# A recommender tower on one core: the first four field pairs looked up by TensorE, and the orders of all engines laid out along one timeline

## The chip, the cores and the metric

The kernel runs on one core of a Trainium2 chip. The metric is the device time of one execution in microseconds (us). TensorE (PE in the profile) multiplies, VectorE (DVE) forms products, ScalarE (ACT) copies and sums, GpSimd (POOL) gathers and sums, SyncE (SP) issues loads.

## The reference, cut to what matters

```python
e = stack([tbl_f[ids[:, f]] for f in range(40)], axis=1)      # 2048 x 40 x 64
z = einsum('bpe,bpe->bp', einsum('bpd,pde->bpe', e[:, i], W), e[:, j])  # all 780 pairs i < j
h = concatenate([z, dense_ctx], axis=1)                       # 2048 x 796
h = maximum(h @ W_top1 + b_top1, 0)                           # 512
h = maximum(h @ W_top2 + b_top2, 0)                           # 256
y = h @ W_top3                                                # 1
```

All is float32. Each table has 1000 to 125000 rows of 64 numbers.

## The kernel before

The batch is cut into 4 blocks of 512 samples. Two fields make a *duo* (20 a block), four duos a *quad*. POOL gathers the rows of a duo with 8 indirect DMAs (2 fields, 4 groups of 128 samples; L542) into `rows`, a ring of 12 duos, so three quads. PE turns a duo by four transposes (L588), and ACT copies it from `turn_ps` into `x` (L788), a ring of 24 duos with the dimension on partitions.

A *unit* is a pair of duos' worth of products: two half-array matmuls of 512 columns into one of three slots of `u_ps`, and one DVE multiplication of 128x1024. There are two kinds. A standing unit (kind "F" or "D", 120 a block) holds the weights still and has the embedding dimension on partitions (L620). DVE multiplies it by `x` into `fprod`, a ring of 10 (L748), and PE sums it over partitions with two matmuls against `ones` into `z_ps` (L637), in groups of four units. A moving unit (kind "R", 80 a block) has samples on partitions (L616). DVE multiplies it by the gathered `rows` (L735) into `rprod`, and the sum over the 64 dimensions is made by one of three owners: DVE ("V", one reduction, L755), ACT ("A", 16 activations with an accumulator, L797) or POOL ("P", a *fold* of six additions, L557 and L562). The sums land in `zb`, which PE turns (L654). `MOVED` says how many duos each quad meets as moving units; a quad's rows stay in their ring until its last moving unit is multiplied.

The top layers of a block (L668 to L687) run among the units of the next block, those of the last block at the end.

`plan()` writes out the order by hand-set costs: PE walks `ORDER`, POOL walks `POOL`, and ACT and DVE follow `ORDER` with their sums spread over it by `act_pieces` and by slot counts. Each engine works in its own fixed order and waits on semaphores: DVE on `mains_done` (a unit is multiplied), ACT on `turned` and `prods_done`, PE on `prods_done` three units back, POOL on `turned` and on `prods_done` of a quad's last moving unit before it overwrites rows (L537, L539), SP on `mains_done` before it reloads a weight ring (L491, L497). `P_SHARE` hands 0, 0.2, 0.2 and 0.3 of the moving units of the four blocks to POOL, whose folds stand in `POOL` between the gathers.

```python
                    pool.wait_ge(turned, TURN_AT["duo", old_b, old_n] + 1)
                    if ROWS_USE[old_b, old_n // 4] is not None:
                        pool.wait_ge(prods_done, ROWS_USE[old_b, old_n // 4] + 1)
```

Of the kernel before, what the change touches and what calls it, by code (L numbers as in the profile page):

```python
# [21 lines left out]
ALU = mybir.AluOpType  # L23
# [16 lines left out]
MOVED = [0, 3, 4, 6, 7]  # L40
# [7 lines left out]
FPROD_SLOTS = 10  # L48
# [3 lines left out]
RPROD_SLOTS = {"V": 2, "A": 2, "P": 2}  # L52
SUM_LAG = 3
# [27 lines left out]
ZK = ZF + ZR  # L81
DENSE = 16
# [94 lines left out]
UNIT_COST, SUMS_COST, TURN_COST, LAYER_COST = 9, 38, 8, 33  # L177
GATHER_COST, GATHER_DELAY, FOLD_COST = 50, 30, 32
FIRST_GATHER = 45

LEAD = 5

V_EACH = [1, 0, 0, 0]
A_MOST = 2

MLP_GAP = 8

BREAK = 3
P_SHARE = [0.0, 0.2, 0.2, 0.3]
# [8 lines left out]
def plan():  # L198

    order, pool, owner, units = [], [], {}, []  # L200
    t, pool_t = 0, FIRST_GATHER
    arrived, free_row = {}, {}
    turned, gathered, handed = 0, 0, 0
    left_in_quad = {}
    mlp = []
    unit_at = {}
    last_use = {}
    for b in range(NB):
        for n in range(DUOS):
            uses = [("F", f) for f, (_, m, k) in enumerate(STANDING) if n in (m, k)]  # L210
            uses += [("R", r) for r, (_, c, _) in enumerate(MOVING) if CHUNKS_R[c][1] == n]
            last_use[b, n] = uses
    done = {(b, kind): 0 for b in range(NB) for kind in "FR"}

    def x_free(v):

        if v < X_SLOTS:
            return True
        b, n = divmod(v - X_SLOTS, DUOS)
        return all(i < done[b, kind] for kind, i in last_use[b, n])  # L220

    def rows_free(v):
        if v < ROW_SLOTS:
            return True
        b, n = divmod(v - ROW_SLOTS, DUOS)
        if v - ROW_SLOTS >= turned:
            return False
        last = max([r for r, (_, c, _) in enumerate(MOVING) if CHUNKS_R[c][0] == n // 4], default=-1)
        return done[b, "R"] > last

    def advance():

        nonlocal pool_t, gathered, handed
        while True:
            if handed < len(units) - 3 and units[handed][1] != "R":
                handed += 1
            elif handed < len(units) - 3 and owner.get(handed) != "P" and handed in owner:
                handed += 1
            elif handed < len(units) - 3 and owner.get(handed) == "P":
                pool.append(("sum", handed, 0))  # L240
                pool_t = max(pool_t, t) + FOLD_COST
                handed += 1
            elif gathered < 2 * DUOS * NB and rows_free(gathered // 2) and pool_t <= t + GATHER_COST:
                if gathered // 2 >= ROW_SLOTS:
                    pool_t = max(pool_t, t - UNIT_COST)
                pool.append(("gather", gathered // 2, gathered % 2))
                pool_t += GATHER_COST
                arrived[gathered // 2] = pool_t + GATHER_DELAY
                gathered += 1
            else:  # L250
                return

    def turn():
        nonlocal t, turned
        order.append(("duo", *divmod(turned, DUOS)))
        turned += 1
        t += TURN_COST

    def deal(rest, b):

        to_a = 0
        for i, w in enumerate(rest):
            dealt[b] += P_SHARE[b]
            if dealt[b] >= 1:
                owner[w] = "P"
                dealt[b] -= 1
            elif to_a < A_MOST and (i + 1) * A_MOST >= (to_a + 1) * len(rest) or len(rest) <= A_MOST:
                owner[w] = "A"
                to_a += 1
            else:  # L270
                owner[w] = "V"

    dealt = [0.0] * NB

    def may_turn(by):
        advance()
        return turned < DUOS * NB and turned in arrived and gathered >= 2 * turned + 2 and (
            arrived[turned] <= by) and x_free(turned)

    sums = []  # L280
    window, next_step, since = [], 0, 0
    for b in range(NB):
        f = r = 0
        while f < NF or r < NR:
            base = DUOS * b
            advance()

            ready_f = f < NF and base + STANDING[f][1] < turned
            ready_r = r < NR and base + CHUNKS_R[MOVING[r][1]][1] < turned and (
                arrived.get(base + 4 * CHUNKS_R[MOVING[r][1]][0] + 3, t + 1) <= t)  # L290
            ahead = min(f + 3, NF - 1)
            if f < NF and base + STANDING[ahead][1] >= turned and may_turn(t):
                turn()
                continue
            want_r = r < NR and r * (NF - 8) <= (f - 4) * NR
            if want_r and ready_r:
                kind = "R"
            elif ready_f:
                kind = "F"
            elif ready_r:  # L300
                kind = "R"
            else:

                while not may_turn(t):
                    t += 5
                turn()
                continue
            u = len(units)
            while sums and sums[0][0] <= u:
                _, sb, sg = sums.pop(0)  # L310

                for i, w in enumerate(reversed(window)):
                    if i < V_EACH[b]:
                        owner[w] = "V"
                deal([w for w in window if w not in owner], b)
                window = []
                advance()
                order.append(("sum", sb, sg))
                t += SUMS_COST
                if sb == b - 1 and sg == GROUPS - 1:  # L320
                    mlp = tail_of(b - 1)
                since = 0
            if since == BREAK:

                if mlp and len(units) >= next_step and turned > base + STANDING[min(f, NF - 1)][1] + 1:
                    what = mlp.pop(0)
                    order.append(what)
                    t += TURN_COST if what[0] == "zr" else LAYER_COST
                    next_step = len(units) + (0 if what[0] == "zr" else MLP_GAP)
                elif may_turn(t):  # L330
                    turn()
            if kind == "R":
                units.append((b, *MOVING[r]))
                r += 1
                window.append(u)
            else:
                units.append((b, *STANDING[f]))
                if f % GROUP == GROUP - 1:
                    sums.append((u + 1 + SUM_LAG, b, f // GROUP))
                f += 1  # L340
            done[b, "F"], done[b, "R"] = f, r
            order.append(("unit", b, u))
            t += UNIT_COST
            since += 1
# [530 lines left out]
```

## Time and profile before

| what | value |
|---|---|
| median of 3 runs | 1796.88 us (1794.99 to 1799.6) |
| the profiled execution | 1791.05 us |
| its span, first to last instruction | 1788.9 us |
| mean granted TensorE clock | 0.853 |
| busy: PE, DVE, ACT, POOL | 72%, 57%, 44%, 44% |

The span is what the trace covers; 2.15 us of the execution lie around it. Busy shares are means over stages that have different limits. "Remote" or "another core or an unknown queue" in a wait means that no releaser was found at the time when the wait ended; on one core it is a sign that the engine's wait was over before it went on.

### The profile page before, as it was taken

To read this page: it belongs to the slowest core of one execution; us is meant where nothing else is said; L and a number is where in the kernel's file an instruction comes from. 1 tells how busy PE (TensorE), PEld (TensorE's weight loads), DVE (VectorE), ACT (ScalarE), POOL (GpSimd) and SP (SyncE) were. 2 spreads that over 40 slices of the span, in tenths; PEclk is the share of its full clock that TensorE was granted. 3 is DMA by queue.
4 is the path that set the end of the run, shared out by engine and by line. 5 is a ranking of instruction groups with operands and counts; after the bars stand their busy time and mean duration, and the time that the engine had idled before them with its cause. 6 is when DMAs were issued, how large, how long until landed. Compare 5 with 4: busy or idle time off the path is not lost.

```text
span 1788.9 us, 21262 instructions
## 1 busy us (share of the span) xinstructions
PE 1290.8 (72%) x5792; PEld 454.7 (25%) x5792; DVE 1024.4 (57%) x891; ACT 791.3 (44%) x5801; POOL 783.1 (44%) x976
## 2 busy tenths in 40 slices
PE   2200748398597377879679577778679778899999
PEld 1000212132132122323223122233223223333333
DVE  0000739297495355558578254557569555679980
ACT  0000217277382244537466234446457335365671
POOL 7774060603304365562622654553442666622320
PEclk9555879688699698889889788889889978999999
DMA  3110111111111111111111111111111111111110
GB/s 111 29 29 21 27 43 40 36 47 51 37 48 48 32 44 45 44 47 46 46 48 53 34 45 42 45 48 45 42 49 47 46 45 47 56 42 47 52 32 0
DMA packets 67103, 77.65 MB, mean 43 GB/s; under 512 B 15460, under 2 KB 46180, under 8 KB 66856
## 3 DMA queue, kind: packets, MB, share of 16 engines
q1 hardware_dynamic: 46496, 55.27, 10.2%
q0 software_dynamic: 20480, 21.01, 5.2%
q8 instruction: 47, 0.77, 0.2%
q14 instruction: 72, 0.59, 0.1%
q10 hardware_dynamic: 8, 0.01, 0.0%
HBM read 76.22 MB, written 0.01 MB: 43 GB/s over the span
## 4 chain that ended last, share of the span: by engine, by line
PE 55%; another core or an unknown queue 28%; DVE 7%; issue 7%; POOL 1%; ACT 1%; DMA 0%; DVEq 0%; ACTq 0%
PE u_ps L620 21%; PE u_ps L616 15%; PE z_ps L637 11%; DVE fprod L748 3%; PE turn_ps L668 3%; PE turn_ps L588 2%; DVE rprod_A L735 2%; DVE rprod_V L735 1%; POOL rows L542 1%; PE turn_ps L678 1%; PE u_ps L668 1%; DVE zb L755 1%; PE u_ps L678 0%; DVE rprod_P L735 0%
## 5 line engine op out<-in xcount | busy, mean ns | idle before, releaser
L748 DVE TENSOR_TENSOR fprod<-u_ps,x 128x1024 f32<-128x1024 f32 x480 | 574.0, 1216 | 574.5 <-remote 390.8
L797 ACT ACTIVATE rprod_A<-rprod_A 128x64 f32<-128x64 f32 x2832 | 680.7, 242 | 397.9 <-DVE rprod_A L735 276.0
L542 POOL DMA_INDIRECT rows<-in_tbl,ids_all x640 | 604.4, 944 | 519.1 <-issue 450.4
L620 PE MATMUL u_ps<-x,wf_ring 64*128 64x512 f32 x1920 | 549.9, 657 | 326.3 <-DVE fprod L748 117.5
L797 ACT ACTIVATION_READ_ACCUMULATOR rprod_A<-rprod_A 128x1 f32 x2832 | 533.1, 188 | 76.4 <-issue 75.8
L616 PE MATMUL u_ps<-wr_ring,x 64*128 64x512 f32 x1280 | 381.8, 664 | 133.9 <-DVE fprod L748 55.8
L557 POOL TENSOR_TENSOR rprod_P<-rprod_P 128x512 f32<-128x512 f32 x275 | 166.2, 604 | 426.0 <-DVE rprod_P L735 408.6
L620 PEld LDWEIGHTS u_ps<-x,wf_ring 64*128 64x128 f32 x1920 | 184.4, 198 | 600.5 <-issue 316.2
L637 PE MATMUL z_ps<-fprod,ones 128*32 128x512 f32 x1920 | 263.5, 626 | 0.0
L735 DVE TENSOR_TENSOR rprod_A<-u_ps,rows 128x1024 f32<-128x1024 f32 x177 | 215.0, 1215 | 65.8 <-remote 33.8
L616 PEld LDWEIGHTS u_ps<-wr_ring,x 64*128 64x128 f32 x1280 | 124.2, 201 | 338.6 <-issue 187.4
L788 ACT COPY x<-turn_ps 128x512 f32<-128x512 f32 x80 | 45.9, 573 | 249.7 <-remote 179.8
L735 DVE TENSOR_TENSOR rprod_V<-u_ps,rows 128x1024 f32<-128x1024 f32 x88 | 107.0, 1218 | 73.8 <-remote 46.0
L755 DVE TENSOR_REDUCE zb<-rprod_V 128x16 f32<-128x1024 f32 x88 | 106.2, 1209 | 0.3
L637 PEld LDWEIGHTS z_ps<-fprod,ones 128*32 128x32 f32 x1920 | 56.8, 113 | 193.0 <-issue 138.6
L668 PE MATMUL turn_ps<-z_sb,mlp_sb 128*128 128x512 f32 (+2 forms) x182 | 84.1, 606 | 0.9 <-ACT z_sb L813 0.9
L588 PE MATMUL turn_ps<-ident,rows 128*128 128x128 f32 x320 | 59.2, 313 | 33.6 <-DMA rows<-in_tbl,ids_all 33.6
L735 DVE TENSOR_TENSOR rprod_P<-u_ps,rows 128x1024 f32<-128x1024 f32 x55 | 66.8, 1215 | 7.0 <-PE u_ps L616 2.9
L588 PEld LDWEIGHTS turn_ps<-ident,rows 128*128 128x128 f32 x320 | 38.0, 155 | 103.4 <-issue 103.4
L668 PEld LDWEIGHTS turn_ps<-z_sb,mlp_sb 128*128 128x128 f32 (+2 forms) x182 | 32.3, 189 | 51.2 <-issue 50.1
L808 ACT COPY z_sb<-z_ps 128x512 f32<-128x512 f32 (+1 forms) x16 | 9.2, 573 | 79.8 <-remote 74.8
L822 ACT ACTIVATE h_sb<-turn_ps,mlp_sb 128x512 f32<-128x512 f32 x13 | 8.9, 685 | 79.3 <-PE turn_ps L668 58.8
(29 smaller groups left out, 119.7 us busy)
## 6 DMA issues: line engine op xcount, KB each, us to landing
wf_ring<-in_w_standing SPq DMA_DIRECT2D x240, 128.0 KB
wr_ring<-in_w_moving SPq DMA_DIRECT2D x80, 256.0 KB
rows<-in_tbl,ids_all POOLq DMA_INDIRECT x640
mlp_sb<-in_mlp SPq DMA_DIRECT2D x1, 2308.0 KB
ids_all<-in_ids SPq DMA_DIRECT2D x1, 320.0 KB, 2.9
z_sb<-in_dense_t SPq DMA_DIRECT2D x4, 32.0 KB
out_y<-h_sb ACTq DMA_DIRECT2D x4, 2.0 KB
```

Of the source, the lines that this page charges most:

```text
L542: nc.gpsimd.indirect_dma_start(rows[:, v % ROW_SLOTS, s, par * DIM:(par + 1) * DIM], None, tables[f], bass.IndirectOffsetOnAxis(ap=ids_all ...
L557: nc.gpsimd.tensor_tensor(of[:, :, 0:width], of[:, :, 0:width], of[:, :, width:2 * width], ALU.add).then_inc(fold_step, 1)
L588: op = pe.transpose(bank[:, s * P:(s + 1) * P], rows[:, v % ROW_SLOTS, s, :], ident[:])
L616: op = pe.matmul(u_ps[:, bank + half, :], x[on, x_slot(b, of), k * P:(k + 1) * P], wr_ring[on, c % WR_SLOTS, :], start=True, stop=True)
L620: op = pe.matmul(u_ps[:, bank + half, :], wf_ring[on, c % WF_SLOTS, f % HALF * P:(f % HALF + 1) * P], x[on, x_slot(b, m), :], start=True, ...
L637: op = pe.matmul(z_ps[32 * strip:32 * strip + 32, :], ones[:, 30 - row:62 - row], fprod[:, f % FPROD_SLOTS, t % 2, :], start=(r < strips), ...
L668: op = pe.matmul(bank[:, :], w1_sb[0:n_rows, k, m * P:(m + 1) * P], z_sb[0:n_rows, z_slot(b, k), :], start=(k == 0), stop=(k == ZK - 1))
L735: nc.vector.tensor_tensor(products_of(u).rearrange("p h (a d) -> p h a d", a=4), u_ps[:, bank:bank + 2, :].rearrange("p h (a d) -> p h a d ...
L748: nc.vector.tensor_tensor(fprod[:, f % FPROD_SLOTS], u_ps[:, bank:bank + 2, :], other, ALU.mult).then_inc(prods_done, 1)
L755: nc.vector.tensor_reduce(zb[:, s, FOLD * c:FOLD * (c + 1)], products_of(u).rearrange("p h (e d) -> p (h e) d", d=DIM), AX.X, ALU.add).the ...
L788: nc.scalar.copy(x[:, v % X_SLOTS, :], bank[:, :]).then_inc(turn_read, 1)
L797: op = nc.scalar.activation(of[:, j, :], of[:, j, :], ACT.Copy, accum_out=zb[:, s, FOLD * c + j:FOLD * c + j + 1])
```

## The change

1. `MOVED` goes from `[0, 3, 4, 6, 7]` to `[0, 4, 6, 8, 10]`: 112 moving and 88 standing units a block, still 200. `zb` becomes a ring of chunks; four turns of it a block instead of three, three chunks of `z_ps` instead of four.
2. Duos 0 to 3 of the first block are no longer gathered. ACT loads their 8 tables (1000 or 1250 rows on 125 partitions, 8 or 10 rows each) and their ids, broadcast to 125 partitions. DVE builds 68 one-hot matrices (`build`), PE multiplies 68 times (`duo`, `v < HOT`). The ids lie in ring slots 0 to 3 of `rows` and in POOL's product slots, so POOL gathers duos 4 to 11 at once and waits for `hot_built` before duo 12.
3. A class `Plan` replaces `plan()` and `act_pieces`: it keeps one clock for each engine, with a cost for each step, and writes an order for each of PE, DVE, ACT and POOL. It turns duos up to 8 ahead (`LEAD`), gives a moving unit to ACT when ACT is free, to POOL only when gathering is at least `ROWS_LEAD` (5) duos ahead or has no free rows, and to DVE otherwise.
4. `fprod` has 8 slots instead of 10, ACT's `rprod` 3 instead of 2. The weights of the top layers are loaded after the lookups (their place holds the tables), the dense inputs from ACT's queue instead of SP's.

The diff, cut to its core:

```diff
-MOVED = [0, 3, 4, 6, 7]
+MOVED = [0, 4, 6, 8, 10]
-FPROD_SLOTS = 10
+FPROD_SLOTS = 8
-RPROD_SLOTS = {"V": 2, "A": 2, "P": 2}
+RPROD_SLOTS = {'V': 2, 'A': 3, 'P': 2}
+HOT = 4
+HOT_PARTS = 125
+LEAD, LEAST, ROWS_LEAD = 8, 3, 5
-P_SHARE = [0.0, 0.2, 0.2, 0.3]
+A_MOST, P_MOST = 1.5, 2
+    def run_pool(self, until):
+        while self.pool_t < until:
+            v = self.gathered // 2
+            free = self.rows_free(v) if v < DUOS * NB else None
+            fold = self.queue["P"][0] if self.queue["P"] else None
+            fold_at = max(self.pool_t, self.prod_at[fold]) if fold is not None else None
+            gather_at = max(self.pool_t, free) if free is not None else None
+            hurry = v - len(self.turned_at) < ROWS_LEAD
+            if gather_at is not None and (fold is None or gather_at <= fold_at and hurry or gather_at + T_GATHER < fold_at):
...
+                self.pool.append(("gather", v, self.gathered % 2))
+                self.pool_t = gather_at + T_GATHER
...
+            elif fold is not None:
...
+                self.fold()
+    def owner_of(self, u, ready):
+        at = max(ready, self.dve_t)
+        lead = self.gathered // 2 - len(self.turned_at)
+        idle = self.rows_free(self.gathered // 2) is None if self.gathered // 2 < DUOS * NB else True
+        backlog = len(self.parts) * T_PART + max(0.0, self.act_t - at)
+        if self.slot_free("A") <= at and backlog <= A_MOST * T_PART * FOLD / 2:
+            self.owner[u] = "A"
+        elif self.slot_free("P") <= at and len(self.queue["P"]) < P_MOST and (lead >= ROWS_LEAD or idle):
+            self.owner[u] = "P"
+        else:
+            self.owner[u] = "V"
...
             def gather(v, par):
                 b, n = divmod(v, DUOS)
-                if v >= ROW_SLOTS and par == 0:
+                if ROW_SLOTS <= v < ROW_SLOTS + HOT and par == 0:
+                    pool.wait_ge(hot_built, len(HOT_STEPS))
+                    pool.sem_inc(rows_free, 1)
+                elif v >= ROW_SLOTS and par == 0:
...
+                if v < HOT:
+                    for i in range(HOT_END[v - 1] if v else 0, HOT_END[v]):
+                        h, c = HOT_STEPS[i]
+                        if c == 0:
+                            pe.wait_ge(hot_in[h], 2 * 16)
+                        pe.wait_ge(hot_built, i + 1)
+                        at = HOT_AT[h] + DIM * c
+                        op = pe.matmul(bank[h % 2 * DIM:(h % 2 + 1) * DIM, :], tables_sb[:, at:at + DIM],
+                                       hot[0:HOT_PARTS, i % HOT_SLOTS, :], start=(c == 0),
+                                       stop=(c == HOT_SPLIT[h] - 1))
...
+            def build(i):
...
+                nc.vector.tensor_scalar(hot[0:HOT_PARTS, i % HOT_SLOTS, :], hot_ids[h][0:HOT_PARTS, :],
+                                        row_of[0:HOT_PARTS, split, c:c + 1], None,
+                                        ALU.is_equal).then_inc(hot_built, 1)
...
+            for h, f in enumerate(HOT_FIELDS):
+                at = HOT_AT[h]
+                act.dma_start(hot_ids[h][0:HOT_PARTS, :],
+                              first_ids[h:h + 1, :].partition_broadcast(HOT_PARTS)).then_inc(hot_in[h], 16)
+                act.dma_start(tables_sb[:, at:at + DIM * HOT_SPLIT[h]],
+                              tables[f].rearrange("(p r) d -> p (r d)", p=HOT_PARTS)).then_inc(hot_in[h], 16)
```

## Rows read from the trace of the kernel before

**Rows 1.** The head of the page: span and busy shares.

```profile
span 1788.9 us, 21262 instructions
...
PE 1290.8 (72%) x5792; PEld 454.7 (25%) x5792; DVE 1024.4 (57%) x891; ACT 791.3 (44%) x5801; POOL 783.1 (44%) x976
```

**Rows 2.** Granted TensorE clock in 40 slices of 44.7 us, tenths.

```profile
PEclk9555879688699698889889788889889978999999
```

**Rows 3.** Waits of DVE, whole span: us in total, times, longest.

```profile
DVE fprod L748 <- remote: 390.8, 44, 54.8
DVE fprod L748 <- issue: 86.1, 11, 28.0
...
DVE rprod_V L735 <- remote: 46.0, 9, 13.0
DVE rprod_A L735 <- remote: 33.8, 7, 9.3
```

**Rows 4.** Timeline of all engines, 554 to 622 us: start, duration, engine, line.

```profile
554.38 0.94 POOL L542 DMA_INDIRECT rows<-in_tbl,ids_all  x1 [85.67 <-issue]
554.63 3.48 DVE L748 TENSOR_TENSOR fprod<-u_ps,x 128x1024 f32<-128x1024 f32 x3
...
566.19 1.02 PE L616 MATMUL u_ps<-wr_ring,x 64*128 64x512 f32 x4
...
603.06 0.94 POOL L542 DMA_INDIRECT rows<-in_tbl,ids_all  x1 [0.30 <-issue]
608.58 1.22 DVE L748 TENSOR_TENSOR fprod<-u_ps,x 128x1024 f32<-128x1024 f32 x1 [40.15 <-remote]
...
621.56 1.92 PE L637 MATMUL z_ps<-fprod,ones 128*32 128x512 f32 x16
```

**Rows 5.** Timeline of ACT, 329 to 349 us.

```profile
329.33 0.20 ACT L797 ACTIVATION_READ_ACCUMULATOR rprod_A<-rprod_A 128x1 f32 x1 [0.37 <-issue]
348.21 0.26 ACT L797 ACTIVATE rprod_A<-rprod_A 128x64 f32<-128x64 f32 x1 [18.68 <-issue]
```

**Rows 6.** Stretches with all engines: length, busy us (instructions) of each; clock, DMA.

```profile
31.70:178.70 147.00, 18.64 (x60) 7.34 (x60) 7.39 (x8) 1.76 (x3) 99.83 (x106) 0.55 0.11 27
...
236.70:272.00 35.30, 8.41 (x36) 2.34 (x34) 1.22 (x1) 0.00 (x0) 23.59 (x26) 0.66 0.12 28
272.00:321.90 49.90, 45.42 (x216) 16.09 (x218) 49.20 (x43) 39.98 (x311) 4.72 (x5) 0.93 0.16 46
...
438.90:472.80 33.90, 11.69 (x32) 2.67 (x32) 3.69 (x4) 8.29 (x49) 22.64 (x24) 0.55 0.12 29
...
568.40:608.60 40.20, 1.72 (x8) 0.75 (x8) 0.06 (x2) 0.58 (x1) 27.08 (x29) 0.55 0.10 25
```

**Rows 7.** The gathers alone (L542) in two stretches: POOL busy (count).

```profile
3.90:163.60 159.70, 120.91 (x128) 0.62 0.18 50
228.20:268.00 39.80, 30.18 (x32) 0.71 0.15 39
```

**Rows 8.** Timeline of POOL, 1503 to 1516 us: eight gathers, then a fold.

```profile
1503.03 0.96 POOL L542 DMA_INDIRECT rows<-in_tbl,ids_all  x1 [0.21 <-issue]
...
1512.74 3.33 POOL L557 TENSOR_TENSOR rprod_P<-rprod_P 128x512 f32<-128x512 f32 x5
```

**Rows 9.** Timeline of DVE in the same stretch: its one "remote" wait.

```profile
1510.94 1.23 DVE L735 TENSOR_TENSOR rprod_P<-u_ps,rows 128x1024 f32<-128x1024 f32 x1 [2.38 <-remote]
```

**Rows 10.** Groups of instructions by form: busy us, mean ns, idle before.

```profile
L797 ACT ACTIVATE rprod_A<-rprod_A 128x64 f32<-128x64 f32 x2832 | 680.7, 242 | 397.9 <-DVE rprod_A L735 276.0 <-issue 120.7
L542 POOL DMA_INDIRECT rows<-in_tbl,ids_all x640 | 604.4, 944 | 519.1 <-issue 450.4 <-DVE rprod_V L735 65.1 <-DMA ids_all<-in_ids 2.4
...
L637 PE MATMUL z_ps<-fprod,ones 128*32 128x512 f32 x1920 | 263.5, 626 | 0.0
...
L755 DVE TENSOR_REDUCE zb<-rprod_V 128x16 f32<-128x1024 f32 x88 | 106.2, 1209 | 0.3
```

**Rows 11.** All engines in 1600 to 1700 us, columns as in rows 6.

```profile
1600.00:1700.00 100.00, 99.81 (x512) 35.07 (x510) 92.78 (x82) 60.12 (x462) 30.23 (x58) 1.00 0.17 51
```

**Rows 12.** A load as the page lists it: size, us to landing.

```profile
ids_all<-in_ids SPq DMA_DIRECT2D x1, 320.0 KB, 2.9
```

More of the change, by code:

```diff
@@ L81 @@
 ZK = ZF + ZR
+ZB_SLOTS = ZR + 2
 DENSE = 16
@@ L195, in tail_of @@
             [("l2", b, m) for m in range(M2)] + [("l3", b, 0)])
[L198 to L249, printed above, removed]
@@ L273, in plan @@
[L273 to L344, printed above, removed]
@@ L345, in plan, with fold, part @@
-    b = NB - 1
-    deal(window, b)
-    order += [("sum", *s[1:]) for s in sums]
-    order += tail_of(b)
-    units += [(NB, "", 0, 0)] * 3
-    advance()
-    del units[-3:]
-    return order, pool, owner, units
-ORDER, POOL, OWNER, ALL = plan()
+    def fold(self):
+        u = self.queue["P"].pop(0)
+        self.pool.append(("sum", u, 0))
+        self.pool_t = max(self.pool_t, self.prod_at[u]) + T_FOLD
+        self.rsum_at[u] = self.pool_t + LAG_POOL
+    def part(self):
+        u, j = self.parts.pop(0)
+        self.act.append(("part", u, j))
+        self.act_t = max(self.act_t, self.prod_at[u]) + T_PART
+        if j + 2 == FOLD:
+            self.rsum_at[u] = self.act_t + LAG_ACT
@@ new lines, in run_act, with do_act, vsum @@
+    def run_act(self, until):
+        while self.parts and max(self.act_t, self.prod_at[self.parts[0][0]]) < until:
+            self.part()
+    def do_act(self, what, ready, time):
+        self.run_act(ready)
+        self.act.append(what)
+        self.act_t = max(self.act_t, ready) + time
+        return self.act_t + LAG_ACT
+    def vsum(self):
+        u = self.queue["V"].pop(0)
+        self.dve.append(("sum", u))
+        self.dve_t = max(self.dve_t, self.prod_at[u] - LAG_DVE) + T_VSUM
+        self.rsum_at[u] = self.dve_t + LAG_DVE
@@ new lines, in step_ready @@
+    def step_ready(self, ev):
+        what, b, n = ev
+        at = self.bank_at
+        if what == "zr":
+            for u in self.r_units:
+                if self.units[u][0] == b and FOLD * self.units[u][2] < P * (n + 1):
+                    if u not in self.rsum_at:
+                        return None
+                    at = max(at, self.rsum_at[u])
+        elif what == "l1":
+            at = max(at, self.z_at[ZF * (b + 1) - 1]) if len(self.z_at) >= ZF * (b + 1) else None
+        return at
@@ new lines, in do_step @@
+    def do_step(self, ev):
+        what, b, n = ev
+        self.order.append(ev)
+        if what == "zr":
+            while self.step_ready(ev) is None:
+                late = [u for u in self.r_units if u not in self.rsum_at and self.units[u][0] == b]
+                e = self.owner[late[0]]
+                if e == "A":
+                    self.part()
+                elif e == "V":
+                    self.vsum()
+                elif self.queue["P"]:
+                    self.fold()
+        passes = {"zr": T_DUO / T_PASS, "l1": ZK, "l2": M1, "l3": M2}[what]
+        ready = self.step_ready(ev)
+        self.pe_t = max(self.pe_t + self.turn_to("turn"), ready) + T_PASS * passes
+        self.mode = "turn"
+        self.done[ev] = self.pe_t + LAG_PE
+        self.bank_at = self.do_act(("copy", ev), self.done[ev], T_COPY if what in ("zr", "l3") else T_RELU)
@@ L356 @@
+PLAN = Plan().run()
+ORDER, POOL, OWNER, ALL = PLAN.order, PLAN.pool, PLAN.owner, PLAN.units
 F_UNITS = [u for u, (_, kind, _, _) in enumerate(ALL) if kind != "R"]
```

468 lines of the change are left out of this document (373 added, 95 removed).

## Prediction

> **What bounds the kernel now.** I read the busy shares first. No engine is near full: PE 72%, DVE 57%, ACT and POOL 44% [rows 1]. So something makes them wait for each other, and the granted clock falls to its lower level (0.5, 1.2 GHz) again and again in the first half and stays at the upper one only at the end [rows 2]. Next the waits of DVE: 390.8 + 46.0 + 33.8 us end with no releaser, and of the 86.1 us called "issue" 28.0 lie before the first product, which leaves 58.1 [rows 3]. Together 528.7 us are lost, 30% of the span.
>
> The timeline tells what they are. At 554.38 POOL begins a run of gathers; DVE goes on for some ten microseconds. The unit that PE starts at 566.19 is done at 567.21, yet DVE takes its next product at 608.58, 4.6 us after the last gather ends [rows 4]. It is no wait for data: in another such run ACT stands for 18.68 us between two instructions of one sum, where no semaphore lies [rows 5]. So a run of gathers without a break holds DVE and ACT (SP's reloads depend on the same products). The stretches give the price. In 31.7 to 178.7 DVE is busy 7.39 us of 147.0, so 139.6 are lost, and that run has 128 gathers [rows 6, 7]. Runs of 32 lose 35.3 - 1.22 = 34.1 and 33.9 - 3.69 = 30.2; the run of 40 loses 40.1 [rows 6, 7]. These three make 104.4 us for 104 gathers: **1.0 us lost for each gather in a long run**. Eight gathers with a fold of 3.33 us behind them hold DVE for 2.38 us [rows 8, 9]: **0.3 us for each gather in a short run**. The first run costs 139.6; the other 512 gathers cost 528.7 - 139.6 = 389.1, or 0.76 each, because three runs of 32 in the first block are followed by shorter runs, cut by folds.
>
> Between the runs the pace is set by PE or DVE. In 1600 to 1700 PE is busy 99.81 of 100 us and DVE does 82 operations, 1.22 us each: PE bounds [rows 11]. In 272 to 321.9 DVE is busy 49.20 of 49.9 us with 43 operations, 1.16 us each: DVE bounds [rows 6].
>
> The Trainium skill (SBUF — State Buffer, section on two separate sides) says that among engines only the port pair of DVE and GpSimd is contended, for one instruction at a time, and that ACT never waits there. The trace disagrees: ACT stands too, for 18.68 us [rows 5]. By that rule the holds would not be the gathers' doing; what that would give is the third rival below.
>
> **The change, part by part.** The sum is made against the profiled execution, 1791.05 us, of which 1788.9 are span; it lies 5.8 us below the median of the runs, so 6 are added at the end.
>
> *Start.* A gather comes every 159.7 / 128 = 1.25 us [rows 7]. The first run falls from 128 gathers to 64 (duos 4 to 11) plus 32 (duos 12 to 15, when `hot_built` has come), so it ends near 4 + 96 x 1.25 = 124 us instead of 163.5: 139.6 - 40 = 100 us lost, **-40**. The 68 builds of 125x512 are not in the trace; between 0 and half of the 128x1024 form (1.16 / 2 = 0.58 us) they cost 0 to 39 us of DVE, which waits 28.0 us there anyway [rows 3]; I take 0. If the run holds DVE before the builds are done, POOL itself waits for them at duo 12, which breaks the run; 40 us of gathers then come later and the gain is about 0. If the early lookups get so much work done that nothing is lost there, it is -140. The 68 matmuls have 512 columns like a half unit, of which four records take 1.02 us [rows 4]; at 0.5 to 2 us a pair 17 to 68 us of PE, in a stretch where it is busy 18.64 of 147.0 [rows 6]. Nothing.
>
> *Later gathers.* 512 again, but the folds go elsewhere. In `run_pool` a gather goes before a waiting fold as long as gathering is fewer than 5 duos ahead of turning, and `owner_of` gives POOL no new sums in that state. Each block needs 160 x 1.25 = 200 us of gathers, and rows come free a quad at a time: at 14%, 36%, 64% and 100% of the moving units. Turning runs up to 8 duos ahead of need. So at a block's start gathering is hardly ahead, and its third and fourth quad make one run of 64, the fifth a run of 32. Only for the two quads of the next block, late in a block, can the lead reach 5 and let folds in. If all runs stay whole: 512 x 1.0 = 512, +123. If those two quads (192 gathers in three blocks) are cut: 320 + 192 x 0.3 = 378, **-11**. If nearly all are cut: 512 x 0.3 = 154, -235. Between the ends I take the middle, as the lead condition is met for part of each block; the row nearest to it is 0.76, near which it stays.
>
> *Pace.* 32 standing units less a block, 128 in all. Four of them are summed by PE in 1.92 us [rows 4], so 61 us of PE go; by the mean of the whole trace it would be 263.5 / 480 x 128 = 70 [rows 10]. That moves the bound from 1.22 to 1.16 us an operation: 888 x 0.06 = -53. But 128 more sums over the dimension are to be made, 448. On ACT one takes 680.7 / 177 = 3.85 us [rows 10]; some 60 fit in a block, 240 in all. POOL, with 200 us of gathers a block, takes about 70. DVE gets 100 to 138 instead of 88, at 1.16 to 1.21 us [rows 6, 10]: +14 to +58. Net -39 to +5, **-17**. The shorter `fprod` ring is covered by the earlier sums that the planner forces; without that cover PE's sums would wait, which the bound 1.22 holds. One turn of `zb` more a block is four small matmuls, under 1 us each time.
>
> *Queues.* The load of the top weights on SP stands behind the unit that already needs a later duo than the one it waits for, so nothing behind it (the weight rings) is late; the weights are used a block later. The dense loads on ACT's queue are four issues. Nothing.
>
> Sum: 1791 - 40 - 11 - 17 = 1723, and 6 to the level of the runs: **1729**, said as 1725.
>
> **The rivals.** *Whole runs.* POOL's own order loses its cuts, and the runs of 64 and 32 hold DVE and ACT throughout: 1791 - 40 + 123 - 17 + 6 = 1863, slower. For it speaks that the hurry condition is met for most of a block, and that every run of 32 or more in the trace lost 1.0 us a gather. Against it: a held DVE also delays the products that free the next rows, so POOL stops sooner. It decides from 0.87 us a gather on: 512 x 0.87 = 445 is +56, and 1791 - 40 + 56 - 17 + 6 = 1796, the time before.
>
> *Cut runs.* The order puts a fold behind every few gathers: 1791 - 40 - 235 - 17 + 6 = 1505. For it speaks that ACT can take only half of 448 sums, so the planner has reason to use POOL; against it the hurry rule.
>
> *The timeline holds.* If the holds come from the old order's own lateness and not from the gathers, none is left: 1791 - 529 - 17 + 6 = 1251. Against it is the stop inside a sum.
>
> *Tables late.* The 8 tables and 8 broadcast ids are 4.2 MB. A load of 320 KB landed in 2.9 us [rows 12], 110 KB a microsecond; at that rate they take 38 us, about as long as the old duo 3. If they came three times slower, the lookups would end near 120 us, POOL would wait at duo 12, and the start would gain nothing: 1769. The Trainium skill (DMA: Bandwidth & Descriptors, section on why a DMA increments its semaphore by 16) says that a load from SP or ACT runs on as many engines, up to 16, as divide its partition counts; for 125 partitions that is 5. By it an estimate of the landing is 38 x 16 / 5 = 122 us, and the sum would be this rival's. No row here has such a load.
>
> **How the numbers follow.** Cut late quads 0.43 (1650 to 1790), whole runs 0.23 (1790 to 1880), cut runs 0.22 (1430 to 1600), tables late 0.06, the timeline holds 0.06. Changes under 0.3% can't be told from none here: 1791 to 1802. Faster: 0.39 of the first case, 0.22, 0.06 and 0.04, together 0.71; same 0.07; slower 0.22. The range leaves out the timeline and the edges of the two outer cases: 1480 to 1865. The first case alone has 1650 to 1790.
>
> **What would show it.** Right: DVE's product number 20 before 150 us (now behind 178); waits of DVE with no releaser near 480 us; runs of 64 gathers at the starts of blocks two to four, each followed by a stretch without products of 60 us or more; 40 to 100 folds; DVE at 1.16 to 1.2 us an operation between runs. Wrong: products going on through a run of 32 gathers (the hold is not the gathers'), a run of folds and gathers of four to eight throughout (much faster), or an idle PE until 100 us with the tables still landing.

## The result, and the profile after

The changed kernel takes **1894.79 us** (median of 10 runs, 1887.45 to 1902.02) against 1795.93 us (median of 10, 1788.84 to 1805.86): a ratio of **1.0559, 95% interval 1.0529 to 1.0589**. It is slower by 99 us, where 1725 was forecast. Its profiled execution spans 1893.4 us, 104.5 more than that of before.

The head of the page and its clock row answer [rows 1, 2]:

```profile
span 1893.4 us, 23235 instructions
...
PE 1289.9 (68%) x5416; PEld 454.5 (24%) x5416; DVE 1072.7 (57%) x978; ACT 1093.9 (58%) x8297; POOL 861.2 (45%) x1132
...
PEclk9668696987965969696995597969699568799999
```

PE is busy for the same time as before (1290) although it has 376 matmuls fewer: more of it ran at the lower clock level (mean granted clock 0.819, before 0.853). ACT has 300 us more work, as 255 of the 448 moving sums went to it (before 177 of 320). The waits of DVE (total us, times, longest) answer [rows 3]:

```profile
DVE rprod_A L1028 <- remote: 279.0, 15, 31.4
DVE fprod L1041 <- remote: 176.1, 18, 25.5
DVE rprod_V L1028 <- remote: 60.3, 10, 11.5
...
DVE fprod L1041 <- issue: 45.3, 6, 10.0
...
DVE acts L1004 <- remote: 33.4, 13, 5.1
```

279.0 + 176.1 + 60.3 = 515.4 us of products wait with no releaser, where before had 470.6; the 33.4 us of the builds come on top. In what follows, "hold" says only that DVE gets nothing to do while gathers run; which engine is slowed is taken up where the prediction is answered. The first gather run without a break in the second block stands for the others. DVE's timeline (start, duration) answers [rows 4]; POOL gathers 64 times between 520.5 and 600.1:

```profile
521.13 5.75 DVE L1041 TENSOR_TENSOR fprod<-u_ps,x 128x1024 f32<-128x1024 f32 x5 [1.69 <-PE u_ps L893]
552.37 1.22 DVE L1041 TENSOR_TENSOR fprod<-u_ps,x 128x1024 f32<-128x1024 f32 x1 [25.49 <-remote]
563.56 1.22 DVE L1041 TENSOR_TENSOR fprod<-u_ps,x 128x1024 f32<-128x1024 f32 x1 [9.98 <-remote]
574.76 1.22 DVE L1028 TENSOR_TENSOR rprod_A<-u_ps,rows 128x1024 f32<-128x1024 f32 x1 [9.98 <-remote]
585.97 1.22 DVE L1041 TENSOR_TENSOR fprod<-u_ps,x 128x1024 f32<-128x1024 f32 x1 [9.98 <-remote]
607.69 1.23 DVE L1028 TENSOR_TENSOR rprod_A<-u_ps,rows 128x1024 f32<-128x1024 f32 x1 [20.50 <-remote]
```

25.5 + 3 x 10.0 + 20.5 = 76 us lost for 64 gathers. The same picture on ACT, at the end of that run, answers [rows 5]: a copy that waited 52.62 us, and then instructions of one sum 1.4 us apart, where outside the runs the median is 0.14 us:

```profile
597.16 0.58 ACT L1106 COPY acts<-turn_ps 128x512 f32<-128x512 f32 x1 [52.62 <-remote]
...
599.80 0.24 ACT L1090 ACTIVATE rprod_A<-rprod_A 128x64 f32<-128x64 f32 x1
600.66 0.20 ACT L1090 ACTIVATION_READ_ACCUMULATOR rprod_A<-rprod_A 128x1 f32 x1 [0.61 <-issue]
602.06 0.26 ACT L1090 ACTIVATE rprod_A<-rprod_A 128x64 f32<-128x64 f32 x1 [1.20 <-issue]
603.47 0.20 ACT L1090 ACTIVATION_READ_ACCUMULATOR rprod_A<-rprod_A 128x1 f32 x1 [1.15 <-issue]
```

Stretches (length, then PE, PEld, DVE, ACT, POOL, clock) answer [rows 6, 11]: two runs of gathers, and 100 us of the last block in which PE bounds:

```profile
103.60:143.20 39.60, 15.38 (x74) 5.32 (x70) 5.93 (x5) 1.17 (x2) 30.15 (x32) 0.72 0.14 33
520.50:600.10 79.60, 20.71 (x76) 7.02 (x72) 10.64 (x9) 7.38 (x50) 60.38 (x64) 0.59 0.14 33
...
1640.00:1740.00 100.00, 99.91 (x452) 37.55 (x448) 83.31 (x73) 95.19 (x756) 33.25 (x61) 1.00 0.16 46
```

The list of all gathers by start time shows the new runs: 64 in 5.2 to 93.8, 32 in 103.6 to 143.2, and then 512 more as three runs of 64 and ten of 32. Not one run is cut. Before, only five of the runs after the first had 24 gathers or more (three of 32, one of 40, one of 24).

**Where the 104.5 us are.** Four parts, from the start of DVE's product number 21, the end of its last product and its idle times over 3 us between them:

| part | before | after | difference |
|---|---|---|---|
| to product 21 | 207.4 | 167.9 | -39.5 |
| idle times of DVE over 3 us after it | 402.3 | 575.3 | +173.0 |
| the rest up to the last product | 1137.1 | 1104.2 | -32.9 |
| after the last product | 42.2 | 46.0 | +3.8 |

The sum is the 104.5 us, but for rounding. The whole loss is in the second row, and nearly all of that row lies in runs of gathers: 549 of the 575 us, before 397 of 402.

### The profile page after: what moved, and what is told of

It reads as the page before. It is cut to its first block, busy times and chain, and to the rows that moved or that the text cites. A ratio compares the mean times of both kernels' runs of the same rounds, so it can differ in the third digit from the quotient of the medians.

```text
span 1893.4 us, 23235 instructions
## 1 busy us (share of the span) xinstructions
PE 1289.9 (68%) x5416; PEld 454.5 (24%) x5416; DVE 1072.7 (57%) x978; ACT 1093.9 (58%) x8297; POOL 861.2 (45%) x1132
## 4 chain that ended last, share of the span: by engine, by line
PE 57%; another core or an unknown queue 28%; issue 8%; DVE 5%; ACTq 2%; ACT 0%; DVEq 0%
PE u_ps L889 22%; PE u_ps L893 16%; PE z_ps L910 9%; PE turn_ps L941 5%; PE turn_ps L861 2%; DVE fprod L1041 2%; DVE rprod_V L1028 1%; ACTq L1135 1%; DVE zb L1047 1%; PE u_ps L941 1%; DVE rprod_A L1028 1%; PE turn_ps L951 1%; PE turn_ps L854 1%; ACTq L1133 0%
## 5 line engine op out<-in xcount | busy, mean ns | idle before, releaser
L1090 ACT ACTIVATE rprod_A<-rprod_A 128x64 f32<-128x64 f32 x4080 | 979.1, 244 | 216.4 <-issue 154.5
L1090 ACT ACTIVATION_READ_ACCUMULATOR rprod_A<-rprod_A 128x1 f32 x4080 | 776.3, 190 | 148.8 <-issue 148.8
L889 PE MATMUL u_ps<-wr_ring,x 64*128 64x512 f32 x1792 | 522.5, 651 | 270.4 <-DVE rprod_A L1028 149.9
L1041 DVE TENSOR_TENSOR fprod<-u_ps,x 128x1024 f32<-128x1024 f32 x352 | 425.2, 1215 | 275.6 <-remote 176.1
L893 PE MATMUL u_ps<-x,wf_ring 64*128 64x512 f32 x1408 | 410.7, 646 | 203.6 <-issue 106.7
L1028 DVE TENSOR_TENSOR rprod_A<-u_ps,rows 128x1024 f32<-128x1024 f32 x255 | 309.1, 1215 | 357.9 <-remote 279.0
L818 POOL TENSOR_TENSOR rprod_P<-rprod_P 128x512 f32<-128x512 f32 (+4 forms) x430 | 260.7, 606 | 413.4 <-DVE rprod_P L1028 386.2
L893 PEld LDWEIGHTS u_ps<-x,wf_ring 64*128 64x128 f32 x1408 | 131.3, 193 | 420.6 <-issue 355.9
L910 PE MATMUL z_ps<-fprod,ones 128*32 128x512 f32 x1408 | 201.3, 623 | 10.9 <-DVE fprod L1041 10.9
L1028 DVE TENSOR_TENSOR rprod_V<-u_ps,rows 128x1024 f32<-128x1024 f32 x107 | 130.2, 1219 | 71.5 <-remote 60.3
L941 PE MATMUL turn_ps<-acts,mlp_sb 128*128 128x512 f32 (+2 forms) x182 | 96.1, 671 | 25.3 <-issue 23.3
```

The source lines that it names most:

```text
L818: nc.gpsimd.tensor_tensor(of[:, :, 0:width], of[:, :, 0:width], of[:, :, width:2 * width], ALU.add).then_inc(fold_step, 1)
L889: op = pe.matmul(u_ps[:, bank + half, :], x[on, x_slot(b, of), k * P:(k + 1) * P], wr_ring[on, c % WR_SLOTS, :], start=True, stop=True)
L893: op = pe.matmul(u_ps[:, bank + half, :], wf_ring[on, c % WF_SLOTS, f % HALF * P:(f % HALF + 1) * P], x[on, x_slot(b, m), :], start=True, ...
L910: op = pe.matmul(z_ps[32 * strip:32 * strip + 32, :], ones[:, 30 - row:62 - row], fprod[:, f % FPROD_SLOTS, t % 2, :], start=(r < strips), ...
L941: op = pe.matmul(bank[:, :], w1_sb[0:n_rows, k, m * P:(m + 1) * P], z_sb[0:n_rows, z_slot(b, k), :], start=(k == 0), stop=(k == ZK - 1))
L1028: nc.vector.tensor_tensor(products_of(u).rearrange("p h (a d) -> p h a d", a=4), u_ps[:, bank:bank + 2, :].rearrange("p h (a d) -> p h a d ...
```

## The experiments

The versions were run in four groups, each beside the kernel before, which took 1778 to 1800 us in them. Ratios are to that neighbour; versions of different groups are best compared by their ratios.

**Theory A, run length:** what holds DVE and ACT is gathers that follow one another on POOL without other work between; the new order has no other work between them. **Rival B, pressure of work:** the newly planned order, or the 112 moving units, makes DVE, ACT or the load queue late, and the stop while gathers run is a coincidence (the expectations call it the order theory). **Rival C, the transfers:** the rows' own DMA traffic takes what the others need, a fixed price for each gather however it is issued (the fixed-price theory).

### Breaks between gathers, and runs made whole

A pause after each four gathers: POOL fills an unused tile three times (128x1024, 0.96 us each). It adds work to POOL and removes none from anything. In both kernels (the condition is always true here):

```diff
+PAUSE = 3
...
                     ).then_inc(rows_in[v % ROW_SLOTS], 16)
+                if (2 * v + par) % 1 == 1 - 1:
+                    for _ in range(PAUSE):
+                        pool.wait_ge(idled, idles[0])
+                        nc.gpsimd.memset(idle[:], 0.0).then_inc(idled, 1)
+                        idles[0] += 1
```

> The changed kernel; after every four gathers POOL fills a scratch tile three times (128x1024 each, about 1 us each, waiting for itself between them), which no one else waits for; nothing else differs. If whole runs of gathers hold DVE and ACT (run-length theory), a break of some 3 us after every 5 us of gathers lets them go on: the loss falls from about 1.0 to 0.3 us a gather or less, so 1893 - 608 x 0.7 = about 1470, or less. If each gather costs the others a fixed time however it is spaced (fixed-price theory), or if the new orders themselves are late (order theory), the time stays at 1890 or rises by the 460 us of filling that POOL has to do.

> The kernel before, with the same three fillings after every four gathers. Run-length theory: its 529 us lost fall to 640 x 0.3 = about 190, so about 1450. Fixed-price theory: no gain, 1790 or more. It also tells what the rest of the change is worth once no run is whole: the difference to the paused changed kernel.

And the opposite, in the kernel before: no sums to POOL, so that nothing stands between its gathers. It moves those 55 sums to ACT and DVE as well, which makes DVE busy 15 us longer.

```diff
-P_SHARE = [0.0, 0.2, 0.2, 0.3]
+P_SHARE = [0.0, 0.0, 0.0, 0.0]
```

> The kernel before with no sums handed to POOL (all four shares zero), so that its runs of gathers have no folds between them; ACT and DVE make those 55 sums. Run-length theory: the 416 later gathers lose 1.0 instead of 0.7 us each, +125, and up to 55 x 1.2 = 66 us of DVE more: 1850 to 1980. Fixed-price theory: only the DVE part, at most 1860. Order theory (the new orders are what is late): no reason for more than the DVE part.

Measured, against 1779.23 us of the kernel before: the kernel after with pauses 1629.1 us (ratio 0.9146, 0.9114 to 0.9178), the kernel before with pauses 1704.84 us (0.9579, 0.9554 to 0.9604), the kernel before with whole runs 1950.08 us (1.0953, 1.0917 to 1.0989). In the kernel after with pauses DVE's waits without a releaser are gone (0.2 us are left), and in the kernel before with pauses none is left. Both times lie above the 1470 and 1450 that were expected: what DVE now waits for has names, PE and POOL's late folds, with POOL busy 80% of the span in the first version and 73% in the second. In the kernel after:

```profile
DVE rprod_A L1037 <- PE u_ps L898: 179.6, 59, 12.4
DVE rprod_P L1037 <- POOL zb L832: 131.1, 9, 34.4
```

In the kernel before with its folds taken away the runs are one of 128, three of 64 and ten of 32, as in the kernel after, but for the first. These thirteen later runs hold DVE for 542 us in its idle times over 3 us, against 397 for the 512 later gathers of before and 549 in the kernel after:

```profile
DVE fprod L748 <- remote: 396.5, 33, 53.4
DVE fprod L748 <- issue: 153.5, 10, 54.8
...
DVE rprod_A L735 <- remote: 75.3, 10, 10.7
```

The holds follow the runs, in either order, so B falls: 456 fillings more on POOL made the changed kernel 266 us faster. C falls too as a fixed price, as the same rows are moved with and without pauses.

### The hurry condition

The prediction named `ROWS_LEAD` as what keeps folds out of the runs. With 2 in place of 5 the planner lets folds in earlier.

```diff
-LEAD, LEAST, ROWS_LEAD = 8, 3, 5
+LEAD, LEAST, ROWS_LEAD = 8, 3, 2
```

> The changed kernel with the planner's threshold at 2 instead of 5 duos: gathers go before folds, and POOL gets no new sums, only while gathering is fewer than 2 duos ahead. By the written orders some 184 of the 608 gathers then stand in runs of 16 or fewer. Run-length theory: 184 x 0.6 = 110 us less, about 1785. Fixed-price theory and order theory: within 1% of 1893, since the planner's own time for the order moves by under 10 us.

Measured 1831.84 us (1.0287, 1.0256 to 1.0319), where the kernel after has 1.0559; the profiled span is 65 us shorter, where 110 were expected. The runs are now cut in part: 10 of 8 gathers, six of 16, two of 24, and ten of 32 to 56. By their sums DVE's waits without a releaser hardly fall:

```profile
DVE rprod_A L1028 <- remote: 295.9, 22, 56.0
DVE fprod L1041 <- remote: 137.2, 22, 20.5
```

With 72.6 of `rprod_V` they are 505.7 us against 515.4. Product 21 comes at 108.1 instead of 167.9 us, but the last 56 of the first 96 gathers now stand in a run from 99.6 to 169.2 us, and its hold behind product 21 takes 60 us back. Behind that run DVE's idle times over 3 us are 463 us against 575, so 113 less, as expected; the rest up to the last product is 49 longer and gives nearly half of it back. Why it is longer is not shown. So the hurry condition is one cause that the runs are whole, but a lower threshold alone doesn't cure it: enough long runs are left.

### How much of a break is enough

The same fillings in other numbers and places, all in the kernel after; `T_GATHER` (the planner's price of four gathers, 5.0) goes up with it: 5.5 with one filling per eight, 6.0 with two per eight or one per four, 6.5 with three per eight or two per four. The diff is that of one per four, against the kernel with pauses; where the break comes once in eight, the loop stands under the condition in the last line.

```diff
-T_GATHER, T_ROWS, T_FOLD = 5.0, 2.5, 3.3
+T_GATHER, T_ROWS, T_FOLD = 6.0, 2.5, 3.3
-PAUSE = 3
+PAUSE = 1
...
+                if (2 * v + par) % 2 == 2 - 1:
```

> The changed kernel with one filling (about 1 us) after every four gathers instead of three, and the planner told that four gathers take 6.0 us. If any short break ends a run, DVE has no wait without a releaser, and with 300 us less of filling than the three-filling version (1629) and sums placed to match it comes to about 1350 to 1450. If a break must be long enough for what has piled up, about 4 us as after the runs of before, 1 us for each 5 is too little: holds come back in part, 1600 to 1850.

> Three fillings (about 3 us) after every eight gathers, the planner told 6.5 us for four. Run-length theory: eight gathers end about when a hold begins (8 to 10 us into a run), so holds are short, at most 0.3 us a gather, 180 in all, and the time 1400 to 1550. If only the share of time in breaks counts (3 of 13 us against 3 of 8), some holds stay and it lies between 1629 and 1893.

> One filling (about 1 us) after every eight gathers, the planner told 5.5 us for four. If any break ends a run: about 1350 to 1450. If the break must match the run: 1 us after 10 us is the smallest share tried, and holds stay for most of each former run, 1750 to 1890.

> Two fillings (about 2 us) after every four gathers, the planner told 6.5 us. By length of break: between one (155 us of holds, 1522) and three (none, but gathers then bound the kernel, 1629): nearly no holds, POOL's order at 7 us for four, 1480 to 1560.

> Two fillings after every eight gathers, the planner told 6.0 us. The break's share is 2 of 12 us, the same as one after four (1522, 155 us of holds). If the share of breaks decides, the same holds and the same time within 2%; if the length of a run between breaks decides (eight against four), more holds, 1550 to 1700; one after eight had 1840.

| break | time us | ratio to before (95%) | DVE waits without a releaser, us |
|---|---|---|---|
| 1 filling per 8 gathers | 1839.67 | 1.0353 (1.0287 to 1.0419) | 451.8 |
| 2 per 8 | 1561.24 | 0.8675 (0.8657 to 0.8693) | 161.6 |
| 1 per 4 | 1521.78 | 0.8564 (0.8486 to 0.8642) | 159.1 |
| 3 per 8 | 1518.78 | 0.8547 (0.8491 to 0.8603) | 97.3 |
| 2 per 4 | 1332.18 | 0.7398 (0.7377 to 0.7418) | 0.6 |
| 3 per 4 (old `T_GATHER`) | 1629.1 | 0.9146 (0.9114 to 0.9178) | 0.2 |

This is what one filling per eight looks like on POOL; by the first row of the table it cures little:

```profile
515.33 0.95 POOL L808 DMA_INDIRECT rows<-in_tbl,ids_all  x1 [0.30 <-issue]
516.28 0.97 POOL L815 MEMSET idle<- 128x1024 f32 x1
517.41 0.95 POOL L808 DMA_INDIRECT rows<-in_tbl,ids_all  x1 [0.17 <-issue]
```

One filling per four came to 1522 us, between the two ranges that were expected for it. Two per eight and one per four leave the same 160 us, and their ratios differ by 1.3%: what counts is nearly the share of a run that is break, and less how finely it is spread. A break is not enough by its length alone either. In the version with the lower threshold, 40 gathers, a fold of 3.5 us and eight more gathers stand between 1004.8 and 1068.3 us, and DVE's wait goes through the fold:

```profile
1072.38 1.23 DVE L1028 TENSOR_TENSOR rprod_A<-u_ps,rows 128x1024 f32<-128x1024 f32 x1 [55.29 <-remote]
```

Two per four is a break of 2 us after 5 us of gathers, and there the holds end. Its 1332 us lie under the 1480 to 1560 that were expected; against one per four PE is busy 64 us less, at a mean clock of 0.991 instead of 0.924. A third filling can take away no more of them and costs POOL's time (its planner wasn't told of the break either, so the 297 us between the last two lines are not the third filling's alone).

### The break that the rows themselves give

POOL waits until its own four gathers have landed, and issues the next four then. No work is added.

```diff
-T_GATHER, T_ROWS, T_FOLD = 5.0, 2.5, 3.3
+T_GATHER, T_ROWS, T_FOLD = 6.5, 2.5, 3.3
...
                     ).then_inc(rows_in[v % ROW_SLOTS], 16)
+                pool.wait_ge(rows_in[v % ROW_SLOTS], 16 * SUBS * (2 * (rows_turn(v) - 1) + par + 1))
```

> No filling: after every four gathers POOL waits until these four have landed, and the planner is told 6.5 us for four. If what piles up is work of the gathers that ends with their landing, the wait is just long enough: no wait of DVE without a releaser is left, and the time is 1450 to 1520. If a break works only by its length (1 us after four left 155 us of holds, 3 us none), it depends on how long a landing takes: with 1.5 to 2.5 us of waiting, little is left, 1480 to 1560. If landings have nothing to do with it and come at once, whole runs return: 1850.

Measured **1334.29 us, ratio 0.7411 (0.7377 to 0.7446)**, 560 us under the changed kernel and below the 1450 to 1560 that were expected of a break that works. POOL's timeline shows the wait, 2.24 us after four gathers:

```profile
302.00 0.94 POOL L804 DMA_INDIRECT rows<-in_tbl,ids_all  x1 [0.30 <-issue]
305.19 0.94 POOL L804 DMA_INDIRECT rows<-in_tbl,ids_all  x1 [2.24 <-DMA rows<-in_tbl,ids_all]
```

On its page PE is busy 91% and the clock stays at the upper level, and DVE's waits have releasers:

```profile
PE 1212.5 (91%) x5416; PEld 427.3 (32%) x5416; DVE 1121.4 (84%) x1022; ACT 1084.7 (82%) x8457; POOL 699.9 (53%) x838
...
PEclk9999999899999999999999999999999999999999
```

```profile
DVE rprod_A L1029 <- PE u_ps L890: 73.6, 49, 5.2
DVE fprod L1042 <- PE u_ps L894: 22.1, 29, 2.3
```

The wait and the two fillings have only the 2 us in common in which POOL issues no gather (and the planner's price), and they end at the same time (1334.29 and 1332.18). The price is not what ends the holds: here POOL issues up to 160 gathers with no other work between them, and both versions with three fillings, whose planners kept the old price, have no holds either. Of all versions run, these two are the fastest.

### What the parts of the change are worth

The old split of units in the kernel after, its new planner and its lookups kept:

```diff
-MOVED = [0, 4, 6, 8, 10]
+MOVED = [0, 3, 4, 6, 7]
```

> The changed kernel with the old division of units (80 moving, 120 standing a block), all else as changed. By the written orders the gathers still stand in whole runs. Run-length theory: still slow, 1850 to 1960, since the runs and not the 112 moving units cost the time. If the moving units (more sums, rows held for more units) were the cause, it falls to 1790 or below.

Measured 1934.47 us (1.0886, 1.079 to 1.0983), slower still than the changed kernel (1.0559). The runs are again three of 64 and ten of 32 behind the first 96 gathers, and they hold DVE for the same time, 552 us against 549. So the 112 moving units are not what made the changed kernel slower. What the old split loses besides lies outside the runs (idle times over 3 us of 84 against 26 us). And the landing wait in the kernel before, its orders untouched:

```diff
+                pool.wait_ge(rows_in[v % ROW_SLOTS], 16 * SUBS * (2 * (v // ROW_SLOTS) + par + 1))
```

> The kernel before, with one wait added: after each four gathers POOL waits until these four have landed. Its written orders are otherwise as they were, with their old price of a gather. Run-length theory: the waits of DVE without a releaser (470.6 us in the kernel before) go to under 20 us, as in the same edit of the kernel after, and the time falls by at least 250 us, to 1350 to 1530: not by all 470, because four gathers now take about 7 instead of 5 us, 640 gathers some 320 us more of POOL, and the old order leaves folds and gathers late where they meet. Then the difference to the 1334 us of the kernel after with the same wait is what the rest of the change is worth where no run holds DVE: 20 to 200 us. Rival, the rest of the change is worth nothing or less: the time is at or under 1334. Rival, the gain of the wait came from the newly planned orders and not from the broken runs: the time stays above 1600.

Measured 1533.9 us (0.8528, 0.8509 to 0.8547); 2.1 us of DVE's waits are without a releaser. That is 265 us less than before, and 4 us above the range that was expected. Against the 1334.29 us of the changed kernel with the same wait the rest of the change is worth **200 us** once no run holds DVE (with one difference besides: the changed kernel's planner was told the longer gather, the old orders were not). The rows show where the old order loses them, in folds that come late for DVE and rows that come late for PE's turns:

```profile
DVE fprod L749 <- PE u_ps L621: 176.6, 72, 37.2
DVE rprod_P L736 <- POOL zb L563: 143.7, 22, 13.8
```

```profile
PE turn_ps L589 <- DMA rows<-in_tbl,ids_all: 115.0, 20, 21.7
```

In the terms of the table above the 201.3 us between the two spans are 31.5 at the start (126.7 against 95.2 for product 21) and 197.6 in idle times of DVE over 3 us (222.2 against 24.6), less 27 in the rest, where the changed kernel gives DVE more sums.

## Why the prediction was wrong

**The term *Later gathers* failed.** The prediction had the price of a long run (1.0 us lost per gather), the three possible sums (-11, +123, -235) and the condition that decides, and chose the wrong one. Its reason was that late in a block the lead of gathering reaches 5, so that the two quads of the next block (192 gathers in three blocks) would be cut by folds. None was: all 512 later gathers stand in runs of 32 and 64. So the rival *whole runs* is what happened. The runs bear it out: three of 64 and ten of 32 hold DVE for 549 us in the changed kernel, for 542 in the old order without folds (9.5% slower than before) and for 552 with the old split of units, and the changed kernel with breaks of 2 us or more per eight gathers is 8.5% to 26% faster than before.

The assumption that needed a closer look was "takes the middle". The order is a list that can be written out without a chip: how many gathers stand between two folds is in the program, and no trace is needed to count it. Counting would have left only one of the three sums.

**The price of a short run was too low as well.** The 0.3 us was read off one run of eight. In DVE's idle times over 3 us the trace of before has 0.24 us a gather in its seven later runs of 8, but 0.68 in the ten of 12, 0.80 in the eight of 16, 0.95 in the two of 20 and 1.02 in the three of 32. At 0.68 to 0.80 us the two quads, cut into runs of 12 to 16, would cost 131 to 154 us and not 58, and the term would be +62 to +85 where -11 was put.

**The size of the rival.** The later idle times are 575.3 us: the three runs of 64 lose 221 (1.15 us a gather), the ten of 32 lose 328 (1.02), and 26 lie outside the runs. That is +173 in place of +123. The rest came out at -33 instead of -17, the end at +4. Together 1791 - 40 + 173 - 33 + 4 = 1895 instead of 1863. Of the signs, the runs of 64 came at the start of blocks two to four, but no 60 us without a product: DVE's longest wait is 31.4 us.

**Start, -40: the sum right, its making not.** Product 21 came 39.5 us earlier, in part by luck. The two first runs ended at 143.2 us and not near 124: 64 gathers took 88.6 us (1.38 each), and POOL then waited 9.8 us for `hot_built`. That is what the prediction feared: the run held DVE in the midst of its builds, which come one in some 5 us from 79 us on, and the first product stands right behind a late build (all 68 take 33 us of DVE, which the prediction put at 0):

```profile
11.32 0.49 DVE L1004 TENSOR_SCALAR acts<-rows,row_of 125x512 f32<-125x512 int32 x1 [10.16 <-DMA mlp_sb<-in_tbl]
17.16 7.42 DVE L1004 TENSOR_SCALAR acts<-rows,row_of 125x512 f32<-125x512 int32 x18 [5.36 <-DMA mlp_sb<-in_tbl]
26.13 5.24 DVE L1004 TENSOR_SCALAR acts<-rows,row_of 125x512 f32<-125x512 int32 x13 [1.55 <-DMA mlp_sb<-in_tbl]
...
79.25 0.49 DVE L1004 TENSOR_SCALAR acts<-rprod_P,row_of 125x512 f32<-125x512 int32 x1 [3.74 <-remote]
84.18 0.48 DVE L1004 TENSOR_SCALAR acts<-rprod_P,row_of 125x512 f32<-125x512 int32 x1 [4.44 <-remote]
...
98.20 0.49 DVE L1004 TENSOR_SCALAR acts<-rprod_P,row_of 125x512 f32<-125x512 int32 x1 [3.01 <-remote]
99.64 1.22 DVE L1041 TENSOR_TENSOR fprod<-u_ps,x 128x1024 f32<-128x1024 f32 x1 [0.95 <-remote]
```

The gain came out as forecast because the lookups let the first products begin together with many turned duos, at 99.6 us instead of in a trickle from 29.1 us on. The mark set for it, product 20 before 150 us, was missed (166.7). With two fillings per four gathers product 21 comes at 93.8 us, so the lookups themselves are not the limit.

**Tables late** did not happen: the last wait of DVE for a table is the 1.55 us before 26.13. The estimate of 122 us from the Trainium skill (DMA: Bandwidth & Descriptors, why a DMA increments its semaphore by 16) is not borne out as a time of landing: all packets of these loads, 4.22 MB on ACT's queue, run between 1.7 and 42.6 us, near the 38 us of the sum. Whether each load ran on 5 engines no row here shows.

**Pace, -17: right in sign, too small** (-33). A quarter of all stretches of 20 products take at most 26.1 us against 27.8. The bound of 1.16 us an operation is not borne out where PE has the top layers to make as well: in 1640 to 1740 PE is busy 99.91 us and DVE makes 73 operations, 1.37 us each. **Queues:** nothing, as forecast; no wait of an engine names the dense inputs or the top weights.

**The timeline holds** (1251) did not happen: its condition, that the holds come from the old order's lateness, is refuted by the pauses. The planned order does reach 1334 us when the holds are taken away, and the plan cannot do that by itself: it has a price for a gather on POOL and none for what the gather does to the others.

**Which engine is slowed was read wrongly**, and the reading is in the prediction: ACT's 18.68 us [rows 5] are not inside a sum. In the trace the instruction at 329.33 us ends one sum (it updates `r_sums`), and that at 348.21 begins the next and waits for `prods_done`, so for a product of DVE. The prediction's argument against the last rival falls with it, though the pauses bear out its outcome. DVE in turn waits for PE. In the run of 520 to 600 us the trace records the updates of `mains_done` at 552.34, 563.54, 574.74 and 585.94 us, and DVE's products begin 0.02 to 0.03 us behind them. The PE units that make these updates ended, as the profile models it, at 529.01, 529.87, 530.73 and 555.81 us. So "remote" here is an update recorded long after the work it reports, and not a wait that was over before. DVE's own updates are prompt: PE goes on 0.14 us after DVE's product of 552.37 us has ended:

```profile
529.70 1.02 PE L889 MATMUL u_ps<-wr_ring,x 64*128 64x512 f32 x4
553.73 2.08 PE L893 MATMUL u_ps<-x,wf_ring 64*128 64x512 f32 x4 [23.00 <-DVE fprod L1041]
564.84 2.08 PE L889 MATMUL u_ps<-wr_ring,x 64*128 64x512 f32 x4 [7.98 <-issue]
```

The updates stand 11.20 us apart, with eight PE instructions to each (four weight loads, four matmuls): 1.40 us an instruction, the pace of ACT's instructions at 602 us. Of ACT's instructions that wait for no semaphore, none begins more than 2.8 us after the one before it, in either kernel. So a run of gathers slows the instructions of PE and ACT, or what reports their end, and DVE waits for PE.

**What stays open** is the mechanism. The runs show that gathers issued one behind the other on POOL do this until POOL pauses, and that 2 us in 7 are enough (SP's waits without a releaser, 604.5 us in the changed kernel, vanish with the landing wait too, but SP depends on the others' work). They don't show which resource is taken. It is not the bytes: they are the same in the fast and in the slow versions, and in the run shown the DMA engines are busy 14% of the time, at 33 GB/s. Whether PE's matmuls themselves end late or only their updates come late can't be told, as their ends are modelled. And each run on record comes with a span and a clock from the profiler, so whether the holds are there in an execution without it is not shown.

## What to carry to other kernels

A plan that lays all engines along one timeline is as good as its prices: before one is trusted, look in the trace for waits without a releaser, see what another engine does at that time, and look up which semaphore the waiting instruction needs before saying that no data is missing. If a run of indirect gathers holds the other engines, give it breaks (let the issuing engine wait for each four gathers to land): here that one wait took the changed kernel from 1895 to 1334 us, and the old one from 1799 to 1534. And where the order is written out by the program, count in it what the price depends on, here gathers between two folds, before choosing among cases.

## What was unexpected of the hardware

- Gathers issued without a break every 1.25 us slow PE and ACT, though the instructions slowed do not wait for these rows. PE's updates reach DVE one in each 11.2 us (products at 552.37, 563.56, 574.76 and 585.97), the time of nine gathers; ACT's small instructions come 1.4 us apart.
- The loss per gather (DVE's idle times over 3 us) rises with the length of a run, from 0.24 us in runs of 8 to 1.02 in runs of 32 (before) and 1.15 in runs of 64 (after).
- The loss is steep in the share of breaks: 452 us of DVE's waits with 1 us of break per eight gathers, 160 with 2, 97 with 3, none with 4 (as two per four).
- The Trainium skill (SBUF — State Buffer, section on two separate sides) describes the reverse: a DVE instruction that keeps GpSimd from writing the descriptors of its DMAs, while ACT waits for no one. Of the first this trace has a possible sign, a gather of 5.24 us at 19.46 us while DVE builds back to back. The large effect here goes the other way: ACT's instructions without a semaphore come 1.4 us apart while gathers run, and the measurement decides. Whether a port of SBUF is the resource at all is not shown.
- A slower POOL made the kernel faster: with 456 fillings of 0.96 us more on it, 1629 instead of 1895 us.
